# Spreading the entry table, the indices and the mixing weights by products on TensorE in a conditioned-attention kernel

**Trace summary.** One profiled execution on the slowest core, in us unless ns is written; L12 is line 12 of the kernel. 1 busy time (PEld: TensorE's weight loads), 2 busy tenths in 40 slices (PEclk: granted clock), 3 DMA queues, 4 the chain that ended last, 5 costly groups with the idle time before them and its releaser, 6 DMA issues.

```text
span 513.8 us, 15904 instructions
## 1 busy us (share of the span) xinstructions
PE 363.8 (71%) x5632; PEld 271.2 (53%) x5632; DVE 355.8 (69%) x945; ACT 259.7 (51%) x973; POOL 159.5 (31%) x243
## 2 busy tenths in 40 slices
PE   0002646787777400597999998985899899999996
PEld 0002423443444100376777777774777777777785
DVE  6289536899999980275777777664576776677783
ACT  0101514556555510565666666762666666666752
POOL 6603018566776672021122112211112121210100
PEclk9999979899999955579999999999899999999999
DMA  4899743122211125677888888788666678877300
GB/s 134 308 325 341 306 59 96 58 66 76 69 62 47 38 61 134 167 156 159 176 199 186 181 170 176 182 128 198 167 158 171 179 168 166 181 170 160 81 24 22
DMA packets 85013, 75.85 MB, mean 148 GB/s; under 512 B 33957, under 2 KB 81221, under 8 KB 82679
## 3 DMA queue, kind: packets, MB, share of 16 engines
q1 hardware_dynamic: 78118, 41.74, 34.9%
q0 software_dynamic: 6864, 33.72, 23.9%
HBM read 72.11 MB, written 27.29 MB: 193 GB/s over the span
## 4 chain that ended last, share of the span: by engine, by line
PE 33%; DMA 12%; ACT 11%; issue 5%; DVE 2%; ACTq 0%; SPq 0%; DVEq 0%; POOLq 0%
ACT rope L633 7%; PE probT_bank L1094 6%; PE score_banks L1055 5%; DMA kvbuf<-new_scratch,winidx 5%; PE out_bank L1118 5%; ACT window L624 4%; PE keys_bank L1037 4%; PE score_banks L1050 4%; DMA out<-early 3%; PE out_bank L1105 3%; PE out_bank L1119 2%; DMA kvbuf<-in_kv,winidx 2%; PE out_bank L1112 2%; PE probT_bank L1074 1%; DMA new_scratch<-stage,rowidx 1%
## 5 line engine op out<-in xcount | busy, mean ns | idle before, releaser
L633 ACT ACTIVATE rope<-score_banks,negm 128x176 f32<-128x176 f32 x256 | 101.9, 414 | 3.5 <-DVE negm L891 3.5
L891 DVE TENSOR_REDUCE negm<-score_banks 128x2 f32<-128x352 f32 x128 | 61.1, 519 | 56.9 <-PE score_banks L1055 56.3
L901 DVE TENSOR_SCALAR rope<-rope,rinv 128x176 f32<-128x176 f32 x256 | 69.8, 315 | 4.6
L983 PE MATMUL probT_bank<-wts,x2T 128*128 128x512 f32 x128 | 65.6, 639 | 4.3 <-DVE early L751 4.3
L1037 PE MATMUL keys_bank<-ident,kvbuf 88*128 88x88 f32 x256 | 35.6, 265 | 38.9 <-DMA kvbuf<-new_scratch,winidx 21.5
L624 ACT COPY window<-keys_bank 128x352 f32<-128x352 f32 x64 | 49.9, 780 | 24.4 <-PE keys_bank L1037 24.4
L649 ACT COPY early<-probT_bank 128x128 f32<-128x128 f32 x64 | 17.0, 266 | 82.5 <-PE probT_bank L1094 82.5
L478 POOL DMA_INDIRECT kvbuf<-new_scratch,winidx x16 | 17.2, 1073 | 124.3 <-DMA kvbuf<-in_kv,winidx 121.7
L633 ACT ACTIVATION_READ_ACCUMULATOR rope<-score_banks,negm 128x1 f32 x256 | 54.4, 213 | 0.0
L908 DVE COPY rope<-probT_bank 128x512 f32<-128x512 f32 x64 | 44.2, 691 | 13.1 <-PE probT_bank L1074 9.1
L1037 PEld LDWEIGHTS keys_bank<-ident,kvbuf 88*128 88x128 f32 x256 | 24.2, 149 | 50.4 <-ACT window L624 25.4
(11 more groups left out here) (156 smaller groups left out, 698.9 us busy)
## 6 DMA issues: line engine op xcount, KB each, us to landing
value_scratch<-kvbuf SPq DMA_DIRECT2D x16, 704.0 KB
window<-value_scratch SPq DMA_DIRECT2D x16, 512.0 KB, 11.8
work<-in_x SPq DMA_DIRECT2D x16, 256.0 KB, 2.7
new_scratch<-window SPq DMA_DIRECT2D x2, 2048.0 KB, 18.2
out<-early SPq DMA_DIRECT2D x32, 128.0 KB
window<-value_scratch SPq DMA_DIRECT2D x32, 96.0 KB, 9.1
new_scratch<-kvbuf SPq DMA_DIRECT2D x1, 2048.0 KB, 18.2
wts<-in_weights SPq DMA_DIRECT2D x1, 1280.0 KB, 9.4
```

The lines of the kernel that those rows point to most:

```text
L633: ins = a.activation(prob[:, par, P_AT[h]:P_AT[h] + KEYS], psS[:, h, 0:KEYS], ACT.Exp, bias=negm[:, par, h:h + 1], accum_out=sums[:, par, ...
L891: v.tensor_reduce(negm[:, par, 2 * half:2 * half + 2], psS[:, 2 * half:2 * half + 2, 0:KEYS], axis=AX_X, op=ALU.max, negate=True).then_inc ...
L901: ins = v.tensor_scalar(prob[:, par, at], prob[:, par, at], rinv[:, par, h:h + 1], None, ALU.mult)
L983: ins = t_.matmul(psQKV[j][:, :], x2T[:, j, c, :], wqkvT[:, c, :], start=(c == 0), stop=(c == 1))
```

**Old kernel.**

| | us |
|---|---|
| median of 3 runs | 515.9 |
| lowest, highest | 515.22, 519.9 |
| profiled execution | 515.63 |
| its span, first to last instruction | 513.8 |
| busy: PE, DVE, ACT, POOL | 363.8, 355.8, 259.7, 159.5 |
| mean granted TensorE clock | 0.937 of 2.4 GHz |

**Task.**

```python
# 1, 2: two mixing matrices per sequence, chosen by an index of the sequence
x = x + einsum('bct,bcd->bdt', x, W0[subject])      # W0 [8, 32, 32]
x = x + einsum('bct,bcd->bdt', x, W1[condition])    # W1 [200, 32, 32]
# 3: attention over a paged key/value cache, window of 128 keys
q, k, v = rms(x @ Wq.T), rms(x @ Wk.T), x @ Wv.T    # 8 query heads, 4 key heads, 32 wide
q, k = rope(q, pos), rope(k, pos)                   # pos = kv_len + 0..31
k_blocks[block_table[pos // 16], :, pos % 16] = k   # blocks of 16 positions, v alike
x = x + softmax(q @ k_all.T * 256**-0.5, windowed) @ v_all @ Wo.T
# 4: a linear layer with a low-rank adapter chosen per sequence
x = x + (x @ W.T + scale[a] * (x @ A[a].T) @ B[a].T)
```

**Change tried.**

1. The entry table: VectorE writes a diagonal of the entries (`entry_diag`), and one product with ones puts all 384 on every partition, in PSUM (`all_entries`, the bank that is also `psZ`). The compares read it there.
2. The mixing weights: TensorE turns them itself, in four banks. In each bank four products of 512 columns first write the identity, and 64 products of 32 columns add the turned matrices. ScalarE copies the four banks to `mixw`, whose layout changes so that the tile index is innermost. ScalarE, not GpSimd, clears `mixT`. The roles of the two matrices' transposes are exchanged in the host's arrays.
3. The indices: `rows_f` and `win_f` stay float32 and are turned by six products behind `qkv` of tile 1 (`turn_indices`). VectorE copies them, converted, to `rowidx` and `winidx`.
4. `swap` moves from GpSimd to VectorE, right behind `rotate` of the same tile; the waits between the two engines go.
5. The gather of group 1 from the cache moves on GpSimd from pair 15 to pair 14.
6. The first group's keys are turned into two banks in turn, copied by ScalarE and by VectorE.
7. SyncE loses the transfers that did this. `x_in` of pair 2 follows directly on the block stores.

```diff
-            sp.dma_start(d_mix.rearrange("l b n -> b l n"), mix_raw).then_inc(s["mix_store"], 16)
-            sp.wait_ge(s["ent_idx"], 1)
-            sp.dma_start(d_ent, blkw[:, FIRST_ENT:FIRST_ENT + 3]).then_inc(s["ent_out"], 16)
...
-            sp.wait_ge(s["row_idx"], 1)
-            sp.dma_start(d_row, rows_i[:]).then_inc(s["row_out"], 16)
...
-                for j in range(2):
-                    swap(2 * pair + j, j)
...
-                if pair == PAIRS - 1:
+                if pair == PAIRS - 2:
                     pool.wait_ge(s["xt"], TILES)
                     from_cache(1, 1)
...
+            v.tensor_tensor(entry_diag, spread(ident[:], 2, 3), spread(blkw[:, FIRST_ENT:FIRST_ENT + 3], 1, SEQS), ALU.mult
+                            ).then_inc(s["ent_diag"], 1)
...
+            dve.wait_ge(s["turned_idx"], 2)
+            v.tensor_copy(rowidx[:], turned_rows).then_inc(s["rowidx"], 1)
+            v.tensor_copy(winidx[:].rearrange("p k g -> p (k g)"), turned_wins[0:GR]).then_inc(s["winidx"], 1)
...
+            t_.matmul(all_entries, ones, entry_diag.rearrange("p b s -> p (b s)"), start=True, stop=True).then_inc(s["ent_all"], 1)
+            pe.wait_ge(s["mix_gather"], 32)
+            pe.wait_ge(s["eye"], 1)
+            for l in range(2):
+                for h in range(2):
+                    bank = psMix[2 * l + h]
+                    for b in range(SPT):
+                        t_.matmul(bank[ROWS * b:ROWS * b + ROWS, :], eye[0:ROWS, :], spread(eye[0:ROWS, 16 * h:16 * h + 16], 2, TILES),
+                                  start=True, stop=False, skip_group_check=True)
+                    for d in range(16):
+                        at = ROWS * (16 * h + d)
+                        for b in range(SPT):
+                            ins = t_.matmul(bank[ROWS * b:ROWS * b + ROWS, ROWS * d:ROWS * d + ROWS], mix_raw[:, l, at:at + ROWS],
+                                            ident[:, b::SPT], start=False, stop=True, skip_group_check=True)
+                    ins.then_inc(s["mix_turned"], 1)
+            pe.wait_ge(s["mix_kept"], 4)
...
-                        ins = t_.matmul(psMix[4 * half + b][q, ROWS * t:ROWS * t + ROWS], mixw[q, 0, n, :], mixw[q, 1, n, :],
+                        ins = t_.matmul(psMix[4 * half + b][q, ROWS * t:ROWS * t + ROWS], mixw[q, 0, :, n], mixw[q, 1, :, n],
...
+                bank = (psK, psZ)[u % 2]
+                if u == 2:
+                    pe.wait_ge(s["unite"], 2)
+                if u == 3:
+                    pe.wait_ge(s["first_units"], 1)
```

More of the change, by code:

```diff
@@ L185, in build @@
         rem_bci = tmp(SEQS, I32)
+        ones = tmp(P)
+        entry_diag = blk_bc.rearrange("p (b s) -> p b s", s=3)
         remi = sb("remi", [P, 1], I32)
@@ L414, in _ @@
             g.memset(epsb[:], EPS)
+            g.memset(ones, 1.0)
             ch.mark(g.memset(ident[:], 0.0))
@@ L681, in _ @@
                 act.wait_ge(s_blk_st[e], 16)
-            for u in range(UNITS):
-                unit_out(0, 0, u)
+            for u in range(0, UNITS, 2):
+                act.wait_ge(s["unit"], u + 1)
+                a.copy(kT[:, 0, :, 4 * u:4 * u + 4].rearrange("p r o -> p o r"),
+                       psK[:, 0:4 * GR].rearrange("p (o r) -> p o r", o=4)).then_inc(s["unite"], 2)
             for half in range(2):
@@ L761, in rotate, with swap @@
                                             spread(drop(rope[:, bass.ds(n, 1), w, :]), 1, b_ - a_), ALU.mult))
+            def swap(n, j):
+                src = qn[:, j, :].rearrange("p (h u d) -> p h u d", u=2, d=16)
+                dst = rs[:, j, :].rearrange("p (h u d) -> p h u d", u=2, d=16)
+                for a, b, w in ((0, 8, 1), (8, 12, 3)):
+                    ch.mark(v.tensor_tensor(dst[:, a:b], src[:, a:b, ::-1, :],
+                                            spread(drop(rope[:, bass.ds(n, 1), w, :]).rearrange("p (u d) -> p u d", u=2), 1, b - a),
+                                            ALU.mult))
             def finish(n, j, i):
                 ch.wait()
-                dve.wait_ge(s["swap"], n + 1)
                 wait_from(dve, s["qt"], n - 1)
@@ L774, in part2 @@
                         rotate(i * 2 + j, j)
+                        swap(i * 2 + j, j)
                 if s2:
@@ L942, in _ @@
             v.memset(prob.rearrange("p a (j n) -> p a j n", j=2)[:, :, :, KEYS:KEYS + 16], 0.0)
+            for u in range(1, UNITS, 2):
+                dve.wait_ge(s["unit"], u + 1)
+                v.tensor_copy(kT[:, 0, :, 4 * u:4 * u + 4].rearrange("p r o -> p o r"),
+                              psZ[:, 0:4 * GR].rearrange("p (o r) -> p o r", o=4)).then_inc(s["first_units"], 1)
             for half in range(2):
@@ L1143, in period @@
                         final(m - 1)
+            for e in range(2):
+                pe.wait_ge((s_raw[0], s_patched[0])[e], 16)
             for u in range(UNITS):
-                unit(0, 0, u)
+                bank = (psK, psZ)[u % 2]
[3 more added lines that the diff above has]
+                    pe.wait_ge(s["first_units"], 1)
+                for o in range(4):
+                    ins = t_.transpose(bank[:, o * GR:(o + 1) * GR], kvbuf[0:GR, 0, KV * (4 * u + o):KV * (4 * u + o) + P],
+                                       ident[0:GR, 0:GR])
+                ins.then_inc(s["unit"], 1)
+            pe.wait_ge(s["first_units"], 2)
             scores(0, 0, 0, 0)
```

111 lines of the change are left out of this document (55 added, 56 removed).

**After the run.** Faster: a run takes 3.5% less time than it did.

| | before | after |
|---|---|---|
| median, us | 516.8 (4 runs) | 498.4 (4 runs: 496.39 to 502.25) |
| profiled execution; its span | 515.63; 513.8 | 497.69; 495.9 |
| ratio of the times | | 0.9645 (95%: 0.957 to 0.972) |

The kernel is 18 us faster. That is inside the range, but 10.7 us short of the forecast of 487.0 by the profiled execution (497.69). A second measurement of the same changed kernel, beside the experiments, gave a ratio of 0.963 (0.956 to 0.970) and a profile with a span of 489.6 us.

What follows compares the result with a forecast made beforehand. SyncE's queue was taken to hold back the start and VectorE to set the projection loop. Gains of 26.0 us up to the last additions and 2.6 us entering attention, 28.6 off 515.63, gave 487 us, range 472 to 502.

Steps and rivals of the forecast that it cites:

- F15: Time when VectorE adds up pair 15's first two rotated tiles, at the loop's end: forecast 155.7 us against 181.73.
- Part 1: Preamble: mixing weights turned on TensorE, about 15 us of work plus two stalls, mixing from 34 us.
- first xT 44: TensorE's first product of x after mixing, forecast at 44 us against 54.24, bounds 33 to 61.
- Part 2: Preamble: entry table and indices by products; rope done near 44 us, first rotated additions 16.0 us earlier.
- F0: Time when VectorE adds up pair 0's first two rotated tiles: forecast 59.7 us, 16.0 us earlier.
- Part 3: Projection loop: swap on VectorE, rotation and swap 2.4 us instead of 3.16, 6.4 us a pair instead of 6.86.
- F + 5.3: Loop: squares start 5.27 us after a pair's first rotated additions, once the second scatter landed; period 6.28 us.
- Part 4: Entry of attention: first keys through two banks take 4.2 us instead of 6.9, 2.6 us less; zero at worst.
- dear swap: Loop rival: rotation and swap dear on VectorE, its cycle 10.0 us, total 541 us; chance 0.02.
- unchanged loop: Loop rival: period stays 6.86 us because scatter landing, not VectorE, sets it; +7, 494 us; chance 0.11.
- The preamble eats its gain: Preamble rival: TensorE's turn at its upper bound, first product of x at 61 us; +17, 504 us; chance 0.12.
- faster still: Preamble and loop rival: few stalls, F0 near 51 us, period 6.3 us, total 477 us; chance 0.15.

Runs made afterwards that it cites:

- turned on VectorE: Changed kernel with the mixing weights transposed on VectorE in 32 by 32 blocks instead of by TensorE products: ratio 0.940 to the kernel before.
- 64 more products: Changed kernel with the last 64 turning products done a second time into a bank nobody reads: ratio 0.978 to the kernel before.

**Why the prediction was right, and where 10 us went.**

The profiled execution is 10.7 us above the forecast: 6.2 us are there at F15 (161.9 for 155.7), 4.5 behind it.

- **What bounds it: right.** Preamble late by DRAM and SyncE's queue, then VectorE in the loop. Changed alone, each of the two was worth some 10 us at F15.
- **Part 1, first xT 44: wrong by 6.6 us, inside its bounds (33 to 61).** The step that failed is "two stalls of 3.4 us to turning and keep the one that the mixing has". There were three in turning (7.5 us, for 6.8) and two in mixing (7.2, for 3.4). Turning ended at 35.9 in place of 33: it started 1.1 us later (12.4 for 11.3), worked 0.9 us more (15.9 for 15, most of it at half the granted clock) and stalled 0.7 us more. From the start of mixing to the first xT it took 14.1 us in place of the 9.7 that I carried over from before: the same 128 products, but with a second gap. The inference, instructions arriving late past busy DMA engines, held by experiment; the fault was to carry a duration with one gap in it over to a place where there are two.
- **Part 1, the costs: right.** With 60 records in 1.18 us and 68 in 1.29, 19 to 20 ns each (17 to 18 at the full clock: 128 in 2.21, 76 in 1.37), the estimate of 15 to 20 held. Strided operands did not cost double: the 8 us more that I had worked out beside the Trainium skill (SBUF — State Buffer, Door 1: The DMA port swizzle) did not come. Mixing at the full clock took 16 ns a record with such operands (128 in 2.05 us, turned on VectorE), 15 before. The 8 us were too few for a doubling in any case: 384 products are 768 records, 11.5 us at 15 ns.
- **Part 2: right.** First sum of squares 8.0 us behind xT (9.4), F0 15.0 behind xT (15.7). VectorE reached the compares at 17.4 (17.5) and had its rotation table at 43.4 (44). The wait for x of pair 2 is gone.
- **Part 3: right.** Rotation and swap 2.2 us (2.4), period 6.29 (6.28, taken as 6.4), 15 pairs 96.4 us (96). GpSimd's multiplication was what had made the rotations dear. As forecast the loop is now set by scatters and value copies: F + 5.3 for the squares. (The three terms given for it add up to 6.22, not 6.28.) The scatters did not lengthen beside the added work on VectorE: 1.14 us on average before and after.
- **Part 4: right at the keys, unsettled behind them.** The keys gained 2.9 us (2.6; 6.9 less 4.2 is 2.7). But values of group 1 are at F15 + 59.1 before and after, as in "zero at worst, if the first values then come late". The rows that I priced it from end at the first scores; group 1's values, 32 us further on, hang on transfers too. It does not follow that the two banks do nothing there: with one bank the new kernels are at 61.0 to 62.3, and the kernel before at 59.1 and 58.7. Something else in the new kernels costs some 3 us up to this point, 0.8 of it before the first scores, and no run shows what.
- **The rest.** The 4.5 us behind F15 are the 2.6 that did not show and 1.9 more (334.0 for 332.1). Both are within what two executions differ by: the second profile of the changed kernel has 329.9, 2.2 us less than before, and with it the whole gap to the forecast is about 4 us (span 489.6).
- **The rivals.** The dear swap and the unchanged loop fell at the period. "The preamble eats its gain" came a third of the way (6.6 of 17 us), and only by the stalls: the wide products ran side by side, four in 1.06 us at the full clock, and most of the delay arose in mixing, which it had left alone. The start of "faster still" (xT near 35, F0 near 51) was approached only in the kernels turned on VectorE, at 30 to 37 and 53 to 58.

**What to carry to other kernels.**

Hundreds of small products in straight code cost more here than their records: they need their instructions, and these come over the same DMA engines as the bulk loads that run at the start of a kernel; count the gaps, and price each by the DMA load at that time, not by what it was before the change. Before moving a reshuffle to the engine with idle time, ask which engine does it in the fewest instructions. A gain at the entry of a stage can shrink on its way through it: 3.4 us at the first scores were 2.1 us at the second group's values and none that could be measured at the end, so look for the next arrival, not just for the first.

**What was not expected of the hardware.**

- TensorE's idle gaps in straight code: one in about 64 float32 products (128 records), with one packet of 16384 bytes on the instruction queue in each. They are 1.8 to 4.7 us long where the DMA engines are near 100% busy as they begin, 0.3 to 1.4 us with them at 0 to 10%. Much of a short one comes behind the packet: TensorE goes on 1.3 to 1.5 us after its end.
- In the changed kernel the granted clock fell to 1.2 GHz in the first of these gaps (18.8 to 21.9 us), and stayed there to 54 us; four 512-column products took 1.93 us in place of 1.06. (The first four, at 12.39, took 1.93 us too, at a granted clock of 2.4 GHz, right after TensorE's idle start.) With the short gaps the clock stayed at 2.4 GHz until 34 us. The length of a gap alone does not decide it: with 64 more products it stayed at 2.4 GHz through a first gap of 3.12 us and fell at 22 to 24. What made it fall is not shown.
- VectorE transposes 2048 float32 columns in blocks of 32 by 32 in 2.37 us, 1.2 ns a column.
